# Two weight blocks of a quantised layer made as fp16 products of split scales, and three items moved by a block

### What does this kernel compute?

```python
def dequant_gptq(qweight, scales, zeros, groupsize):   # groupsize 128
    K = qweight.shape[0] * PACK
    N = qweight.shape[1]
    k = jnp.arange(K)
    q = qweight[k // PACK, :] >> (k % PACK * 4)[:, None] & 15
    n = jnp.arange(N)
    z = zeros[:, n // PACK] >> (n % PACK * 4)[None, :] & 15
    s = scales.astype(jnp.float32)
    zp = (z.astype(jnp.float32) + 1.0) * s
    g = k // groupsize
    return q.astype(jnp.float32) * s[g] - zp[g]
...
Wg = dequant_gptq(gate_qweight, gate_scales, gate_zeros, GROUPSIZE)   # 512 x 1376
Wu = dequant_gptq(up_qweight, up_scales, up_zeros, GROUPSIZE)         # 512 x 1376
Wd = dequant_gptq(down_qweight, down_scales, down_zeros, GROUPSIZE)   # 1376 x 512
gate = x2 @ Wg
up = x2 @ Wu
inter = gate * jax.nn.sigmoid(gate) * up
out = (inter @ Wd).astype(jnp.float16)
...
x = x + _layernorm(_L0_attn_ref(_layernorm(x, axis=-1), ...))   # the scan
x = x + _layernorm(_L0_ffn_ref(_layernorm(x, axis=-1), ...))    # this layer
x = x + _layernorm(_L1_attn_ref(_layernorm(x, axis=-1), ...))
x = x + _layernorm(_L1_ffn_ref(_layernorm(x, axis=-1), ...))
```

### What was edited?

The fp16 scales of the first two blocks are split, once and ahead of the scan, into two fp16 parts by the factor 2^17+1; their products with the small integers q-z are exact in fp16, and the larger part's product serves as high half, the other's as low half. For these blocks VectorE does two fp16 products for gate and up and two for down, and neither the fp32 product, nor ScalarE's casts, nor the subtractions; the second parts come by an own DMA each. In the prologue the gate and up zero points go behind the sixth convolution, the down zero points and the splits behind the last, and SyncE's stores are eight instead of four. In the order of the quantised layer, the gated product of block 0 goes ahead of the third block's scaling, ScalarE's cast of the third block's integers behind the first silu, the norms of the second sequence's tiles one block later, and the halves of its transposed tiles to the end of the block before.

```diff
@@ -41,6 +41,8 @@
 NPAIR = NCH * QP
 SZ = 2 * KH * P + H
 SLOTS = 4
+AHEAD = 2
+SPLIT = float(2 ** 17 + 1)
 BIG = 1e30
 TINY = 1e-20
 EPS = 1e-5
@@ -189,6 +191,7 @@
     bc_dram = nc.dram_tensor("bc_scratch", [NB, 2 * NS, L], F32).ap()
     rep_dram = nc.dram_tensor("rep_scratch", [2, NCH, P, L], F32).ap()
     c_dram = nc.dram_tensor("c_scratch", [IC, 2, SZ], F16).ap()
+    cs_dram = nc.dram_tensor("cs_scratch", [AHEAD, SZ], F16).ap()
     wr_dram = nc.dram_tensor("wr_scratch", [H, H], F32).ap()
 
     with ExitStack() as ctx:
@@ -279,6 +282,12 @@
         zdi = at("zdi", 88.25, [H], I32)
         zdo = at("zdo", 76, [H], F16)
         shifts = at("shifts", 90.5, [8], I32)
+        sp_t = at("sp_t", 77, [H])
+        sp_d = at("sp_d", 79, [H])
+        sa_gu = at("sa_gu", 88.25, [AHEAD * P], F16)
+        sb_gu = at("sb_gu", 88.75, [AHEAD * P], F16)
+        sa_d = at("sa_d", 75, [H], F16)
+        sb_d = at("sb_d", 89.25, [H], F16)
 
         gu_hi = at("gu_hi", 59, [IC, 2 * KH * P], F16)
         gu_lo = at("gu_lo", 81, [IC, 2 * KH * P], F16)
@@ -288,6 +297,7 @@
         qw = [at(f"qw{s}", k, [SZ], I32) for s, k in enumerate(STG)]
         w32 = [at(f"w32{s}", k, [SZ]) for s, k in enumerate(STG)]
         cw = [at(f"cw{s}", k + 6, [2, SZ], F16) for s, k in enumerate(STG)]
+        cs = [at(f"cs{s}", STG[s] + 12, [SZ], F16) for s in range(AHEAD)]
         q16 = [at("q16_0", 149, [SZ], F16), at("q16_1", 203, [SZ], F16)]
         xf_hi = [at(f"xf_hi{b}", k, [KH, L], F16) for b, k in enumerate([187, 195])]
         xf_lo = [at(f"xf_lo{b}", k, [KH, L], F16) for b, k in enumerate([191, 199])]
...
@@ -534,10 +546,19 @@
                 if b == 0:
                     sp_.wait_ge(z_done, 2)
                     gu = 2 * KH * P
-                    for n, (of_gu, of_d) in enumerate([(zo, zdo), (zs, zds)]):
-                        sp_.dma_start(c_dram[:, n, 0:gu].rearrange("i (r n) -> r i n", n=P),
-                                      of_gu[0:2 * KH, :].rearrange("r (i n) -> r i n", n=P)).then_inc(z_stored, 16)
-                        sp_.dma_start(c_dram[:, n, gu:], of_d[0:IC, :]).then_inc(z_stored, 16)
+                    sp_.dma_start(c_dram[:, 0, 0:gu].rearrange("i (r n) -> r i n", n=P),
+                                  zo[0:2 * KH, :].rearrange("r (i n) -> r i n", n=P)).then_inc(z_stored, 16)
+                    sp_.dma_start(c_dram[:, 0, gu:], zdo[0:IC, :]).then_inc(z_stored, 16)
+                    sp_.dma_start(c_dram[AHEAD:, 1, 0:gu].rearrange("i (r n) -> r i n", n=P),
+                                  zs[0:2 * KH, AHEAD * P:].rearrange("r (i n) -> r i n", n=P)).then_inc(z_stored, 16)
+                    sp_.dma_start(c_dram[AHEAD:, 1, gu:], zds[AHEAD:IC, :]).then_inc(z_stored, 16)
+                    sp_.wait_ge(split_done, 2)
+                    sp_.dma_start(c_dram[0:AHEAD, 1, 0:gu].rearrange("i (r n) -> r i n", n=P),
+                                  sa_gu[0:2 * KH, :].rearrange("r (i n) -> r i n", n=P)).then_inc(z_stored, 16)
+                    sp_.dma_start(c_dram[0:AHEAD, 1, gu:], sa_d[0:AHEAD, :]).then_inc(z_stored, 16)
+                    sp_.dma_start(cs_dram[:, 0:gu].rearrange("i (r n) -> r i n", n=P),
+                                  sb_gu[0:2 * KH, :].rearrange("r (i n) -> r i n", n=P)).then_inc(z_stored, 16)
+                    sp_.dma_start(cs_dram[:, gu:], sb_d[0:AHEAD, :]).then_inc(z_stored, 16)
                 sp_.wait_ge(bc_stored, 16 * (b + 1))
 
             def load_b(b, n):
@@ -602,6 +623,8 @@
                 load(qw[s][:, 2 * KH * P:], qd_in[i].rearrange("r n -> r () n").broadcast_to([16, 8, H]), ld_stage[s])
                 load(cw[s][:].rearrange("p a n -> p (a n)"),
                      c_dram[i:i + 1].rearrange("i a n -> i (a n)").broadcast_to([P, 2 * SZ]), ld_stage[s])
+                if i < AHEAD:
+                    load(cs[i][:], cs_dram[i:i + 1].broadcast_to([P, SZ]), ld_stage[s])
 
             wait_taken(sp_, ("gate", 1, DC - 1))
             load(fc1w[:], fc1_in.rearrange("(k p) n -> p k n", p=P), ld_wr)
@@ -610,7 +633,7 @@
             store_rep(DC + 3)
             load_rep(DC + 3)
             wait_taken(sp_, ("out", 0, NT - 1))
-            sp_.wait_ge(z_stored, 64)
+            sp_.wait_ge(z_stored, 128)
             stage(0)
             store_rep(DC + 4)
             load_rep(DC + 4)
@@ -960,6 +983,8 @@
                 def down(i):
                     k = b * IC + i
                     if b == 0:
+                        if i < AHEAD:
+                            pe.wait_ge(whi_first, AHEAD + i + 1)
                         pe.wait_ge(wlo_d, i + 1)
                     pe.wait_ge(itlo_done, k + 1)
                     if i == 0:
@@ -976,6 +1001,8 @@
                 for i in range(IC):
                     k = b * IC + i
                     if b == 0:
+                        if i < AHEAD:
+                            pe.wait_ge(whi_first, i + 1)
                         pe.wait_ge(wlo_gu, i + 1)
                     for j, name in enumerate("gu"):
                         item = (name, b, i)
@@ -1231,7 +1258,7 @@
             def unpack(i):
 
                 s = i % SLOTS
-                dve.wait_ge(ld_stage[s], 48 * (i // SLOTS + 1))
+                dve.wait_ge(ld_stage[s], 48 * (i // SLOTS + 1) + (16 if s < AHEAD else 0))
                 dve.tensor_scalar(qw[s][:], qw[s][:], shift[:, 0:1], 15, ALU.logical_shift_right,
                                   ALU.bitwise_and).then_inc(q_done, 1)
 
@@ -1243,13 +1270,29 @@
                 dve.wait_ge(q16_used, i + 1)
                 dve.tensor_tensor(w32[i % SLOTS][:], z, sc, ALU.mult).then_inc(w32_done, 1)
 
+            def less_zero(i):
+                z = cw[i][:, 0, :]
+                dve.wait_ge(q16_done, i + 1)
+                dve.tensor_tensor(z, q16[i % 2][:], z, ALU.subtract).then_inc(q16_used, 1)
+                dve.wait_ge(q16_used, i + 1)
+
+            def gate_up_halves(i):
+                n = slice(0, 2 * KH * P)
+                dve.tensor_tensor(gu_hi[:, i, :], cw[i][:, 0, n], cw[i][:, 1, n], ALU.mult).then_inc(whi_first, 1)
+                dve.tensor_tensor(gu_lo[:, i, :], cw[i][:, 0, n], cs[i][:, n], ALU.mult).then_inc(wlo_gu, 1)
+
+            def down_halves(i):
+                n = slice(2 * KH * P, SZ)
+                dve.tensor_tensor(d_hi[:, i, :], cw[i][:, 0, n], cw[i][:, 1, n], ALU.mult).then_inc(whi_first, 1)
+                dve.tensor_tensor(d_lo[:, i, :], cw[i][:, 0, n], cs[i][:, n], ALU.mult).then_inc(wlo_d, 1)
+
             def low_gate_up(i):
-                dve.wait_ge(whi_done, 2 * i + 1)
+                dve.wait_ge(whi_done, 2 * (i - AHEAD) + 1)
                 dve.tensor_tensor(gu_lo[:, i, :], w32[i % SLOTS][:, 0:2 * KH * P], gu_hi[:, i, :], ALU.subtract)\
                     .then_inc(wlo_gu, 1)
 
             def low_down(i):
-                dve.wait_ge(whi_done, 2 * i + 2)
+                dve.wait_ge(whi_done, 2 * (i - AHEAD) + 2)
                 dve.tensor_tensor(d_lo[:, i, :], w32[i % SLOTS][:, 2 * KH * P:], d_hi[:, i, :], ALU.subtract)\
                     .then_inc(wlo_d, 1)
 
@@ -1325,6 +1368,14 @@
                 dve.tensor_reduce(aneg[:].rearrange("p k c g -> p (k c g)"), flat, AX.X, ALU.add)\
                     .then_inc(stk_ready, 1)
 
+            def two_parts(sc, a, b, rows, width):
+
+                t, d = sp_t[0:rows, 0:width], sp_d[0:rows, 0:width]
+                link(dve.tensor_scalar(t, sc, SPLIT, None, ALU.mult))
+                link(dve.tensor_tensor(d, t, sc, ALU.subtract))
+                link(dve.tensor_tensor(a, t, d, ALU.subtract))
+                dve.tensor_tensor(b, sc, a, ALU.subtract).then_inc(split_done, 1)
+
             for c in range(DC):
                 if c == 0:
                     dve.wait_ge(ld_conv, 16 * 2)
@@ -1332,11 +1383,15 @@
                 if c == 3:
                     dve.wait_ge(ld_const, 16 * 6)
                     own_decay()
-            dve.wait_ge(ld_z, 16 * 5)
-            zero_points(zr, 2 * KH, IPAD, zi, zo)
+                if c == 5:
+                    dve.wait_ge(ld_z, 16 * 5)
+                    zero_points(zr, 2 * KH, IPAD, zi, zo)
+            zero_points(zdr, IC, H, zdi, zdo)
+            dve.wait_ge(z_done, 2)
+            two_parts(zs[0:2 * KH, 0:AHEAD * P], sa_gu[0:2 * KH, :], sb_gu[0:2 * KH, :], 2 * KH, AHEAD * P)
+            two_parts(zds[0:AHEAD, :], sa_d[0:AHEAD, :], sb_d[0:AHEAD, :], AHEAD, H)
             dve.wait_ge(sq_ready, 1)
             link(dve.tensor_copy(ssm[0:64, :], psum[0:64, 0, :]))
-            zero_points(zdr, IC, H, zdi, zdo)
             normed_ssm(0)
             dve.wait_ge(a_ready, 1)
             dve.tensor_scalar(aneg[:], aneg[:], -1.0, -TINY, ALU.mult, ALU.min).then_inc(a_ready, 1)
@@ -1353,7 +1408,7 @@
             dve.tensor_tensor(dbu[:, 0], psum[:, Y_BANK:Y_BANK + 2, :],
                               bc[:, 0, :].unsqueeze(1).broadcast_to([P, 2, L]), ALU.mult).then_inc(first_dbu, 1)
 
-            dve.wait_ge(z_stored, 64)
```

(52 more changed lines are left out.)

### Where does the old version spend its time?

One profiled execution on the slowest core, in us unless ns is written; L12 is line 12 of the kernel. 1 busy time (PEld: TensorE's weight loads), 2 busy tenths in 40 slices (PEclk: granted clock), 3 DMA queues, 4 the chain that ended last, 5 costly groups with the idle time before them and its releaser, 6 DMA issues. The chain is left out here.

```text
span 807.7 us, 8437 instructions
## 1 busy us (share of the span) xinstructions
PE 682.9 (85%) x2794; PEld 324.7 (40%) x2794; DVE 686.8 (85%) x691; ACT 472.7 (59%) x809; POOL 480.5 (59%) x252
## 2 busy tenths in 40 slices
PE   8979899988686888563737888899999999999995
PEld 7623333322121223110202323344444556787885
DVE  6789999999999999999999998898275565585778
ACT  5478778886656764857654457767234356323333
POOL 2429999999999999999999950300002014341130
PEclk9999989999888999767766989999999999999998
DMA  8443231335404614632135218962040020000011
GB/s 270 84 137 105 89 126 73 105 130 201 164 4 142 223 52 157 195 130 71 61 130 183 78 43 253 245 179 80 0 157 1 1 105 0 1 1 1 0 54 52
DMA packets 42002, 82.40 MB, mean 102 GB/s; under 512 B 6743, under 2 KB 10240, under 8 KB 41704
## 3 DMA queue, kind: packets, MB, share of 16 engines
q1 hardware_dynamic: 41960, 81.87, 31.8%
HBM read 70.65 MB, written 11.21 MB: 101 GB/s over the span
## 5 line engine op out<-in xcount | busy, mean ns | idle before, releaser
L2338 POOL TENSOR_TENSOR dbu<-rep_du,bc 128x1024 f32<-128x1024 f32 x127 | 296.7, 2363 | 2.1 <-DMA bc<-bc_scratch 0.9
L1825 ACT ACTIVATE psum<-rep_dt,aneg 128x512 f32<-128x512 f32 x256 | 166.2, 682 | 116.1 <-DVE hc L1203 94.7
L1192 DVE TENSOR_TENSOR_SCAN psum<-psum,dbu 128x1024 f32<-128x1024 f32 x89 | 203.4, 2285 | 3.4 <-ACT psum L1825 1.5
L947 PE MATMUL psum<-hc,stk 128*32 128x512 f32 x512 | 83.2, 726 | 64.0 <-POOL hc L2347 46.3
L1203 DVE TENSOR_TENSOR hc<-psum,bc 128x1024 f32<-128x1024 f32 x89 | 108.9, 1224 | 3.1
L2347 POOL TENSOR_TENSOR hc<-hc,bc 128x1024 f32<-128x1024 f32 x39 | 92.0, 2358 | 6.6 <-DVE hc L1192 6.6
L1192 DVE TENSOR_TENSOR_SCAN hc<-psum,dbu 128x1024 f32<-128x1024 f32 x39 | 88.9, 2281 | 1.1 <-ACT psum L1825 0.9
L686 PE MATMUL psum<-xf_hi,gu_hi 128*128 128x512 f16 x176 | 66.8, 379 | 0.4 <-ACT sg L2126 0.2
L686 PE MATMUL psum<-xf_hi,gu_lo 128*128 128x512 f16 x176 | 66.7, 379 | 0.0
L686 PE MATMUL psum<-xf_lo,gu_hi 128*128 128x512 f16 x176 | 66.7, 379 | 0.0
L947 PEld LDWEIGHTS psum<-hc,stk 128*32 128x32 f32 x512 | 12.8, 119 | 119.9 <-issue 63.0
(11 more groups left out here) (292 smaller groups left out, 1430.4 us busy)
## 6 DMA issues: line engine op xcount, KB each, us to landing
rep_dt<-rep_scratch SPq DMA_DIRECT2D x60, 256.0 KB, 3.4
rep_du<-rep_scratch SPq DMA_DIRECT2D x60, 256.0 KB, 4.2
cw<-c_scratch SPq DMA_DIRECT2D x11, 768.0 KB, 7.2
qw<-qgu_in SPq DMA_DIRECT2D x11, 512.0 KB, 4.7
bc<-bc_scratch SPq DMA_DIRECT2D x16, 256.0 KB, 4.8
rep_scratch<-du_t SPq DMA_DIRECT2D x14, 256.0 KB, 2.0
rep_scratch<-dt_t SPq DMA_DIRECT2D x14, 256.0 KB, 2.3
qw<-qd_in SPq DMA_DIRECT2D x11, 256.0 KB, 5.0
```

The lines of the kernel that those rows point to most:

```text
L947: last = pe.matmul(y_rows(k), stk[:], hc[:, (i + k // 2) % HCS, k % 2, :], start=False, stop=(s == GN - 1))
L1192: dve.tensor_tensor_scan(h, a, dbu[:, i % DBS].rearrange("p e t -> p (e t)"), 0.0, ALU.mult, ALU.add)\
L1825: last = act.activation(psum[:, 2 * (i % 2) + e, :], rep_dt[:, cc % 2, k, :], ACT.Exp, scale=aneg[:, k, c, n:n + 1])
L2338: pool.tensor_tensor(dbu[:, i % DBS], rep_du[:, cc % 2, k:k + 2, :], bc[:, n, :].unsqueeze(1).broadcast_to([P, 2, L]), ALU.mult).then_inc( ...
```

### What were the times without the change?

| what | value |
|---|---|
| median of 3 runs | 808.56 us (807.86 to 811.47) |
| profiled execution: own time, span | 809.57 us, 807.7 us |
| busy over the span: PE, DVE, ACT, POOL | 85%, 85%, 59%, 59% |
| 480 to 500 us (end of the scan layer, blocks 0 and 1): PE, DVE busy | 17.96, 17.53 of 20 us |
| 510 to 530 us: PE, DVE busy | 17.53, 19.27 of 20 us |
| 530 to 550 us: PE, DVE busy | 19.83, 18.88 of 20 us |
| granted TensorE clock, 480 to 484 us, 488 to 530 us | 0.50, 1.00 |
| the last 88 us: PE, DVE busy | 78.56, 64.72 us |

### Faster or slower?

New time over old: 0.9957, so close to no change.

The changed kernel takes 806.32 us in the median of 20 runs (804.33 to 810.25), the kernel before in the runs beside it 809.83 us. The ratio is 0.9957, 95% interval 0.9943 to 0.9972: faster by 0.43%, about 3.5 us.

A forecast was written before the change was run, and what follows sets the result against it. It took TensorE waiting for VectorE to bound the quantised layer's head, and VectorE, over 90% busy, the scan. Sum: 808.6 - 4.0 (layer) + 1.8 (ahead of the scan) = 806.4 us; range 803.8 to 809.8.

The forecast's parts named there:

- 4.0 us gained in the quantised layer: Quantised layer: first down product some 2.6 us earlier, plus about half of the other 2.7 us of it_lo waits; minus 4.0 us.
- 1.8 us lost ahead of the scan: Prologue: small VectorE steps (0.5 us) and more SyncE stores (1.4 us) delay the scan; plus 1.8 us, carried on.
- The head: Start of the quantised layer: TensorE waits for VectorE; the first down product was to start some 2.6 us earlier.
- the third block's scaling stood ahead of the gated product: Layer head: VectorE was late because scaling of 0.96 and 1.76 us preceded the first gate-times-up product.
- The price of an fp16 half: Two early blocks on VectorE: 0.95 us per 1,536-column fp16 step, so 1.9 us a block instead of about 3.7.
- The lead of VectorE should swallow half of the other 2.7 us of waits for it_lo: Behind the layer's head: VectorE enters 3 us ahead, removing about half of 2.7 us; TensorE, nearly full, passes it on.
- The prediction's strongest way to lose: Quantised layer: later residual adds and norms eat the head's lead; 1.8 us and worse weight-load order stay, 810 us.
- Its two parts, 0.5 and 1.4 us: Prologue: normalised projections slip 0.5 us from VectorE's small steps; SyncE's eight stores instead of four cost 1.4 us.
- the first broadcast of B has no slack: Prologue: it left at 50.41, takes about 4.3 us, landing just as VectorE's first product with B starts at 54.87.
- The other part, VectorE's: Prologue: eight small steps of 0.3 to 0.7 us each; normalised projections slip 0.5 us.
- thought to fill a gap: Behind the sixth convolution: the small steps largely refill a gap on VectorE that now holds the zero points.

### Why was the prediction right in its result, and wrong in several of its steps?

The forecast was 806.4 us, a gain of 2.2 us made of 4.0 us gained in the quantised layer and 1.8 us lost ahead of the scan. Measured were 806.32 us, and a ratio of 0.9957, or 3.5 us. The direction and the range held, but both terms were off: the layer gave 0.7 us more than forecast, and the work ahead of the scan cost 0.9 us less. That 806.32 lies so near 806.4 is luck, as the kernel before took 808.6 us in the sum and 809.83 beside the changed one.

**The main cause.** The time fell because TensorE waits less for VectorE and ScalarE in the quantised layer of the first sequence, and the larger part of that comes from the order of the work. From the first gate product to the first product of the last layer the kernel before takes 187.13 us and the changed one 182.40, 4.73 us less. With the new order alone (the first gated product earlier, the norms a block later, the halves of the transposed tiles at the end of the block before; weights made as before and no new prologue) it takes 183.97 us, 3.16 us less, and that kernel's time is the changed one's: ratio 0.9959 (0.9941 to 0.9976) against 0.9957 (0.9943 to 0.9972). With the fp16 products in the old order the stretch takes 184.86 us, 2.27 us less, and the time is the same as before: 1.0003 (0.9984 to 1.0022), in runs whose mean granted clock was a little lower (0.915 against 0.919). The two gains overlap; on top of the order the products give another 1.57 us, and the prologue that they need costs 0.9 us. What is left of that, about 0.7 us, is too small for these intervals to show. The stretch leaves out one wait that the products may save: in two kernels with the old way of making weights, whose clock was full there, TensorE waited 0.81 us for the low half of block 0's weights ahead of its first gate product.

**The head: right size, one cause too few.** The first down product was forecast 2.6 us earlier and came 2.55 us earlier after the first gate product. The prediction said that VectorE was late there because the third block's scaling stood ahead of the gated product. With the fp16 products and the scaling still ahead of it, the gain is the full 2.55 us; with the new order and the old way of making the weights it is 1.35 us. So VectorE was late as well because the making of the first two blocks had used up its time; either remedy helps, and the cheaper making alone is enough. The price of an fp16 half was right to 0.3 us (2.2 us a block against 1.9).

**The lead of VectorE should swallow half of the other 2.7 us of waits for it_lo, the low half of the gated product: wrong.** In the kernel with the products in the old order the head is 2.55 us ahead, and the next waits are exactly as long as before, 1.43 and 1.04 us. In that kernel VectorE's scaling of the third block starts 5.28 us after the first gate product instead of 7.91, so VectorE too is 2.6 us earlier, and nothing is gained between the two engines. What took the waits away was the later place of the norms and of GpSimd's residual adds, which follow them. In the kernel before, ScalarE norms two tiles (1.52 us) just ahead of the cast of the gated product's high half, and TensorE's next down product waits for what VectorE makes of that cast. By the traces the second of the two waits comes from the adds: beside them VectorE's steps get longer (the scaling 2.70 us instead of 1.76), and ScalarE waits more than 3 us for VectorE. With only the norms put back, and the adds with them, the waits are there again with 1.37 and 1.04 us, and the stretch takes 183.28 us; no run moved the norms without the adds. Their new place isn't free: the changed kernel waits 0.91 us for it_lo at a later block, against 0.17 before, so that the move nets 0.88 us. The prediction's strongest way to lose, that the later adds and norms would eat the lead, did not come.

**A wait that the prediction left out.** Before the second of the transposed tiles TensorE waited 1.3 us for the low halves of the tile before it. The kernel before makes those halves at the start of the next block, behind everything of the last. With these halves alone put back there the wait is there again and the stretch takes 184.12 us, 1.72 us more. This is the largest single item behind the head, and why the layer gave 4.7 us and not 4.0.

**The prologue: forecast 1.8 us, measured 0.9 us.** (Its two parts, 0.5 and 1.4 us, add up to 1.9; the sum took 1.8.) The step that failed is that the first broadcast of B has no slack, so that four more stores of SyncE would put 1.4 us on the path. The prediction took 4.3 us for its landing, the median of all eight broadcasts; the first one lands in 3.1 us. So it had 1.4 us to spare. With nothing but four more stores added to the kernel before, the broadcasts leave 1.26 us later and the first scan starts not one hundredth later after the last convolution. The slack is nearly used up now: in the changed kernel the first broadcast leaves at 52.38 us, lands at about 55.4 (3.0 us) and is wanted at 55.58, and in the other kernels with this prologue it took up to 3.2 us. The other part, VectorE's, was forecast at 0.5 us and is 0.9 from the start of the sixth convolution to the first scan. The splits behind the last convolution, in the place that the gate and up zero points had, cost 0.37 us more than these. The other 0.5 us comes from the zero points behind the sixth convolution, which were thought to fill a gap. The gap was 1.64 us, the three steps take about 4 us, a second gap of 1.64 us ahead of the last convolution takes up most of the rest, and the first of the steps takes 2.22 us instead of 1.60 (VectorE's timelines, before and in the changed kernel):

```profile
42.34 1.60 DVE L1313 TENSOR_TENSOR zi<-zr,shifts 8x1408 int32<-8x1408 int32 x1
...
34.27 2.22 DVE L1356 TENSOR_TENSOR zi<-zr,shifts 8x1408 int32<-8x1408 int32 x1
```

With the new prologue and the old layer the scan did start 1.9 us later. That is the forecast's size by chance: VectorE waited there for TensorE, whose granted clock fell to 0.73 between 50 and 54 us, and not for the broadcast.

**Why the profile shows 2.1 us and the times 3.5.** In the profiled execution of the changed kernel the granted TensorE clock falls once in the last layer, after more than 200 us at full clock in which TensorE hardly paused (stretches of this kernel: us, busy of PE, PEld, DVE, ACT, POOL, clock, DMA):

```profile
700.00:704.00 4.00, 4.00 (x35) 3.92 (x34) 1.10 (x1) 0.26 (x1) 0.85 (x1) 0.97 0.00 0
704.00:708.00 4.00, 4.00 (x13) 3.19 (x13) 3.64 (x4) 0.00 (x0) 0.00 (x0) 0.60 0.00 0
```

At the lower of the two levels, 1.2 GHz, the same products come every 0.43 us instead of 0.23. The lead of 3.61 us over the kernel before shrinks to 2.05 us within these few microseconds: the first down product behind the fall, of the kernel before and of the changed one (TensorE's timelines):

```profile
710.38 0.39 PE L1053 MATMUL psum<-w_down_hi,h_hi 128*128 128x512 f32 x1
...
708.33 0.39 PE L1080 MATMUL psum<-w_down_hi,h_hi 128*128 128x512 f32 x1
```

Just ahead of the fall TensorE does 32 products of only 48 columns. All eight profiles have these 32, and none of the other seven has a fall there, those with the norms or the transposed halves put back included. So the change does not bring it every time. The last scan, too, starts 4.19 us later than before in the profile of the kernel with the new order alone, which changes nothing ahead of it. Single spans can't be compared to a microsecond here. Stretches within the layer can: three kernels with the same layer gave 187.13, 187.13 and 187.15 us.

### What carries over to other kernels?

When an engine feeds TensorE block by block, list every wait of TensorE in the stage by its releaser and look at what stands just ahead of that releaser on its own engine: moving two unrelated items by a block (the norms, worth 0.88 us, and the halves of transposed tiles, worth 1.72) gave more than cheaper arithmetic did on top of the order (1.57). A lead won at the head didn't pay for later waits here, as the feeding engine moved by the same time. Before charging a delayed transfer, take the landing of that very transfer, not the median of its group.

### What did the runs show of the hardware?

Several of VectorE's steps took longer while GpSimd worked on SBUF. In the kernel before, the subtraction for gu_lo takes 2.29 us instead of 1.22 in a block in which GpSimd adds the residual (GpSimd's and VectorE's timelines):

```profile
513.41 3.40 POOL L2386 TENSOR_TENSOR x<-x,obuf 128x512 f32<-128x512 f32 x2 [37.60 <-ACT obuf L1892]
...
515.61 2.29 DVE L1248 TENSOR_TENSOR gu_lo<-w,gu_hi 128x1024 f16<-128x1024 f32 x1
```

The Trainium skill, in SBUF — State Buffer under "SBUF: two separate sides", calls the port pair that the two share an exclusive lock, held for a whole instruction by whichever starts first: a GpSimd one, or a VectorE one that is in a 2-port mode or has two SBUF inputs. By that rule, the trace agrees: the step has two SBUF inputs and is longer by 1.07 us, and GpSimd's adds end 1.20 us after its start. In the changed kernel, where the adds come a block later, another step pays, 1.75 us instead of 0.68 (VectorE's timeline):

```profile
519.42 1.75 DVE L1450 TENSOR_TENSOR it_lo<-it,it_hi 128x512 f16<-128x512 f32 x1
```

The first zero-point step of the new prologue is a likely case too, but not shown to be one: it begins at 34.27 us and GpSimd's addition for xT runs until 35.0. It takes 2.21 or 2.22 us in all five kernels that place it there and 1.60 us in all three that don't; no run moved GpSimd's addition away.
